# Score products in four groups of 32 array columns in place of two groups of 64

## The diff under test

Each score product of 64 array columns becomes two of 32: the same operands and the same PSUM places, cut at 32 columns of the stationary operand. The products that add the mask of the diagonal in the first two pairs are cut in the same way. Nothing else differs; `P` is 64 and `VW` is 32.

```diff
-                    for e in range(2):
-                        last = mm(bank[P * e:P * e + P, at:at + n], qa[:, 2 * p + e, P * j:P * j + P],
+                    for g in range(4):
+                        e, q0 = divmod(VW * g, P)
+                        last = mm(bank[VW * g:VW * g + VW, at:at + n], qa[:, 2 * p + e, P * j + q0:P * j + q0 + VW],
                                   ka[:, 2 * p + e, k0:k0 + n], start=at == 0 or not ends, stop=not ends)
...
-                    for e in range(2):
-                        last = mm(places[P * e:P * e + P, :, :], ident_b[:, 0:P],
+                    for g in range(4):
+                        q0 = VW * g % P
+                        last = mm(places[VW * g:VW * g + VW, :, :], ident_b[:, q0:q0 + VW],
                                   later_own[:, :].unsqueeze(1).broadcast_to([128, len(ends), P]),
                                   start=False, stop=True)
...
-                    for e in range(2):
-                        k0 = 128 * i + P * e
-                        last = mm(banks_of_second[BANK_OF[n]][P * e:P * e + P, at:at + count], ka[:, h, k0:k0 + P],
+                    for g in range(4):
+                        k0 = 128 * i + VW * g
+                        last = mm(banks_of_second[BANK_OF[n]][VW * g:VW * g + VW, at:at + count], ka[:, h, k0:k0 + VW],
                                   qa[:, h, q0:q0 + count], start=True, stop=True)
```

## What the kernel has to compute

```python
qkv = jnp.einsum('bsd,ndh->bnsh', x, W_qkv)          # x is layer-normed
q, k, v = jnp.split(qkv, 3, axis=-1)
attn = jnp.einsum('bnqh,bnkh->bnqk', q, k) * scale
mask = -1e10 * (1.0 - jnp.tril(jnp.ones((S, S))))
attn = softmax(attn + mask, axis=-1)
out = jnp.einsum('bnqk,bnkh->bnqh', attn, v)
out = jnp.einsum('bds,nhd->bsd', out.reshape(B, -1, S), W_out)
```

## Where the time went without the edit

| what | number |
|---|---|
| time, median of 3 runs | 111.13 us (110.07 to 113.34) |
| the profiled execution's own time | 111.93 us |
| its span on the slowest core (core 4); the 8 cores | 110.2 us; 107.2 to 110.2 us |
| PE busy, matmuls | 96.6 us (88%), 1114 |
| PEld busy (weight loads) | 58.5 us |
| DVE / ACT / POOL busy | 74.8 / 58.4 / 54.4 us |
| PE, DVE, ACT busy from 75 to 85 us | 9.59, 4.93, 5.34 of 10 us |
| PE, DVE, ACT busy from 85 to 95 us | 9.43, 1.16, 7.99 of 10 us |
| chain that ended last: PE | 63% of the span |

### One profiled run, no edit

How to read it: one execution, slowest core, us unless ns; L and a number is a source line. 1 busy time by engine, 2 the same in 40 slices (tenths; PEclk the granted TensorE clock), 3 DMA queues, 4 the chain that set the end, 5 groups by cost and what they waited for, 6 DMA issues and landing times.

```text
span 110.2 us, 3016 instructions; the slowest of 8 cores (107.2 to 110.2 us)
## 1 busy us (share of the span) xinstructions
PE 96.6 (88%) x1114; PEld 58.5 (53%) x1114; DVE 74.8 (68%) x228; ACT 58.4 (53%) x114; POOL 54.4 (49%) x158
## 2 busy tenths in 40 slices
PE   4998996989499897999996999987999989799960
PEld 4997463245136552364644545545444734499750
DVE  5884498998396989997897698896831120373651
ACT  4013472340293796656786466784656996302530
POOL 6679089952203423935755155585493453305020
PEclk9999999999966999999999999999999999999999
DMA  2975424554533320000000000000000000000002
GB/s 62 191 228 145 70 59 139 180 167 137 118 118 115 91 70 6 0 8 0 1 7 0 2 3 6 2 0 7 1 0 6 2 0 0 6 0 0 6 0 95
DMA packets 4545, 5.64 MB, mean 51 GB/s; under 512 B 1100, under 2 KB 2876, under 8 KB 4532
## 3 DMA queue, kind: packets, MB, share of 16 engines
q1 hardware_dynamic: 4028, 4.68, 16.1%
q10 hardware_dynamic: 504, 0.79, 2.2%
HBM read 2.07 MB, written 0.26 MB: 21 GB/s over the span
## 4 chain that ended last, share of the span: by engine, by line
PE 63%; ACT 8%; SPq 8%; issue 7%; DMA 6%; DVE 5%; POOL 1%; ACTq 0%; POOLq 0%; DVEq 0%
PE acc L1108 16%; PE scores L1140 13%; PE scores L1005 9%; SPq L403 8%; PE shared L942 7%; DMA ka<-k_parts 6%; PE scores L942 4%; PE shared L1117 4%; ACT probs L670 3%; DVE masked_scores L810 2%; PE acc L1055 2%; DVE part_max L778 1%; ACT oT L661 1%; PE scores L957 1%; PE scores L1204 1%
## 5 line engine op out<-in xcount | busy, mean ns | idle before, releaser
L670 ACT ACTIVATE probs<-scores 128x512 f32<-128x512 f32 x72 | 39.5, 598 | 18.4 <-PE scores L1140 18.2
L549 POOL TENSOR_SCALAR_AFFINE_SELECT probs<-probs 128x128 f32<-128x128 f32 (+1 forms) x72 | 20.0, 284 | 29.2 <-ACT probs L670 29.0
L1005 PE MATMUL scores<-ka,qa 128*64 128x512 bf16 (+3 forms) x192 | 27.6, 337 | 4.1 <-DMA ka<-k_parts 1.6
L1140 PE MATMUL scores<-qa,ka 128*64 128x512 bf16 (+7 forms) x256 | 27.6, 295 | 0.0
L1108 PE MATMUL acc<-probs,va 128*32 128x512 f32 (+7 forms) x256 | 19.4, 413 | 0.4 <-ACT probs L670 0.4
L1140 PEld LDWEIGHTS scores<-qa,ka 128*64 128x64 bf16 x256 | 12.3, 110 | 9.5 <-ACT probs L670 5.8
L1005 PEld LDWEIGHTS scores<-ka,qa 128*64 128x64 bf16 x192 | 10.1, 112 | 12.3 <-issue 4.1
L803 DVE TENSOR_REDUCE first_max<-scores 128x1 f32<-128x512 f32 x24 | 15.1, 683 | 1.3 <-PE scores L1005 1.1
L778 DVE TENSOR_REDUCE part_max<-scores 128x1 f32<-128x512 f32 (+1 forms) x18 | 11.5, 685 | 4.1 <-PE scores L1005 1.9
L810 DVE CUSTOM_DVE_ANT_0 masked_scores<-scores,later_keys 128x512 bf16<-128x512 f32 (+3 forms) x24 | 11.7, 487 | 2.6 <-PE scores L1005 2.6
L810 DVE CUSTOM_DVE_ANT_0 masked_scores<-scores,later_keys,first_max 128x512 bf16<-128x512 f32 (+3 forms) x24 | 13.1, 548 | 0.2
(11 more groups left out here) (155 smaller groups left out, 127.0 us busy)
## 6 DMA issues: line engine op xcount, KB each, us to landing
ka<-k_parts SPq DMA_DIRECT2D x9, 96.0 KB
ka<-k_parts ACTq DMA_DIRECT2D x5, 128.0 KB
qa<-q_parts SPq DMA_DIRECT2D x9, 64.0 KB
x<-x_keys SPq DMA_DIRECT2D x2, 256.0 KB, 3.6
ka<-k_parts SPq DMA_DIRECT2D x4, 128.0 KB
qa<-q_parts SPq DMA_DIRECT2D x9, 48.0 KB
wr<-w_rest SPq DMA_DIRECT2D x1, 256.0 KB
x<-x_own SPq DMA_DIRECT2D x1, 256.0 KB, 5.3
```

The source lines that it names most:

```text
L549: g.affine_select(out=cols, in_=cols, compare_op=ALU.is_ge, fill=0.0, base=OWN, pattern=[[0, len(places)], [1, P]], channel_multiplier=-1) ...
L670: s.activation(probs[:, n % PSLOTS, :], banks_of_second[BANK_OF[n]][:, :], ACT.Exp, scale=SCALE).then_inc(exp_done, 1)
L1005: last = mm(bank[P * e:P * e + P, at:at + n], qa[:, 2 * p + e, P * j:P * j + P], ka[:, 2 * p + e, k0:k0 + n], start=at == 0 or not ends, s ...
L1140: last = mm(banks_of_second[BANK_OF[n]][P * e:P * e + P, at:at + count], ka[:, h, k0:k0 + P], qa[:, h, q0:q0 + count], start=True, stop=True)
```

## Timing with the edit

Faster: a run takes 2.7% less time than it did.

The changed kernel takes 0.9728 of the time before, with a 95% interval of 0.966 to 0.9796: 111.13 x 0.9728 = 108.1 us, faster by 2.7%. The median of all its runs is 109.26 us (107.58 to 117.95).

What follows compares the result with a forecast made beforehand. TensorE was taken to bound the main loop. Some 18 AV stretches at 0.16 us save 2.9 us, new switches add 1.9 us, net about 1 us less: 110.0 us, range 107.8 to 113.2.

Steps and rivals of the forecast that it cites:

- the reason given for it: Around AV sets in the main loop: the change removes the change of array shape, 2.9 us over some 18 stretches.
- the cost of a pair of switches: Into and out of an AV set on TensorE: about 0.09 + 0.05 + 0.02 = 0.16 us.
- The 0.09 us ahead of a set: From the last score chunk to the AV set: 0.31 us instead of 0.22, the excess being switch.
- the 0.02 us on the chunk behind it: Score chunk after an AV set: costs 0.24 us, against 0.22 for a usual chunk.
- The 0.05 us at the end of the set: AV set holds the array 1.00 us; each further full set in one run costs 0.95 us.
- what is added: Six transposes and three output products in the loop become switches: nine times 0.16 us plus lost overlap, 1.9 us.
- Most is won after 78 us, where no transposes stand: Late main loop, where VectorE has little left to do: most of the net gain of about 1 us.
- the doubled products are free: Score chunks: sixteen short pairs issue in 0.28 us, 17.5 ns each, so eight fit in 0.22 us.
- The strongest way to slower: Some 130 score chunks: four bf16 streams below full rate, 0.27 us instead of 0.22, ending at 117 us; slower chance 0.21.

## Looking back

### Why the prediction came out on the right side, and too small

**Main cause.** The change took away the switches of array shape around the AV sets, 0.25 us for each of some 18 stretches of AV. From the chunk before a set to the second chunk after it took 1.55 us before and 1.30 after; over the first ten sets the difference was 0.25 to 0.31 us each. With only the chunk ahead of each set put back to 64 columns, the loop, timed on core 0 from a product ahead of the first set to the last output product, went from 55.25 us to 58.41, beyond the 57.68 of the kernel before. The direction, and the reason given for it, were right: the kernel takes 0.9728 of its time, 108.1 us, where 110.0 was forecast with a range of 107.8 to 113.2. The size was not: about 1 us less was forecast, and 3.0 us came. Its chance for faster by over 2%, which is what happened, was 0.27, with 0.52 on within 2%. That the time still fell into the range is in part luck: the two terms below, at their measured sizes, make 3.4 us in place of 1.0, and only 2.4 us of them arrived in the loop.

**Mis-sized: the cost of a pair of switches.** The prediction put it at 0.16 us and it was 0.25. The 0.09 us ahead of a set and the 0.02 us on the chunk behind it were read well. The 0.05 us at the end of the set was not: it came from the kernel's last sets in one run, where a further full set seemed to cost 0.95 us without any switch. After the change a set costs 0.86 us, so 0.14 us of the 1.00 was switch. The run of sets held a wait that no row of TensorE names. These are, in the kernel before (core 0), that run of three sets, the GpSimd mask that the second of them needs, the weight loads of the second and third, and the read that follows:

```profile
90.48 2.50 PE L1108 MATMUL acc<-probs,va 128*32 128x384 f32 x40
...
91.04 0.29 POOL L549 TENSOR_SCALAR_AFFINE_SELECT probs<-probs 128x128 f32<-128x128 f32 x1 [0.78 <-ACT probs L670]
...
91.45 1.05 PEld L1108 LDWEIGHTS acc<-probs,va 128*32 128x32 f32 x24 [0.16 <-issue]
...
93.04 0.66 ACT L664 ACTIVATE oT<-acc 128x256 f32<-128x256 f32 x2 [1.57 <-PE acc L1108]
```

and after:

```profile
87.58 2.64 PE L1110 MATMUL acc<-probs,va 128*32 128x384 f32 x40
...
88.28 0.29 POOL L549 TENSOR_SCALAR_AFFINE_SELECT probs<-probs 128x128 f32<-128x128 f32 x1 [0.52 <-ACT probs L670]
88.69 1.05 PEld L1110 LDWEIGHTS acc<-probs,va 128*32 128x32 f32 x24 [0.30 <-issue]
...
90.28 0.66 ACT L664 ACTIVATE oT<-acc 128x256 f32<-128x256 f32 x2 [1.58 <-PE acc L1110]
```

The kernel has the second set wait for this mask. Its weights are loaded 0.12 us after the mask ends in both kernels (91.33 to 91.45, 88.57 to 88.69), and from the end of the mask to the read it is 1.71 us in both, though in the changed kernel the run itself is longer (2.64 us against 2.50). So the length of this run holds a wait and is no price of a set.

**Mis-sized: what is added.** The prediction charged 1.9 us for six transposes and three output products that became odd shapes. The six transposes cost 0.80 us: so much came back when they took 32 columns as well (around the transpose itself 0.28 us for one that meets a busy TensorE, and 0.14 for one that TensorE waits for; longer waits behind them took a part). An output product costs 0.09 us more to the next chunk (0.96 us before, 1.05 after), so three cost about 0.3. Together 1.1 us. Both missed terms made the forecast too small.

**Wrong: where the gain arises.** "Most is won after 78 us, where no transposes stand" failed. The output products cut the loop into four stretches of five sets each. The first two, up to 73 us in the kernel before, hold all but the last of the transposes, and they gained 0.95 and 0.81 us. The two after them gained 0.37 and 0.30. There waits took gain back. The last transpose, which met no wait before, waits 0.36 us for the split maxima. It stands at 80.36 us before and at 78.03 after (core 0):

```profile
80.36 0.22 PE L1021 MATMUL shared<-ident_b,max_parts 128*64 128x128 bf16 x1
```

```profile
78.03 0.22 PE L1023 MATMUL shared<-ident_b,max_parts 128*64 128x128 bf16 x1 [0.36 <-POOL max_parts L539]
```

The third output product waits 0.43 us for ScalarE's copy in place of 0.18. The weight loads behind the mask in the last run of sets wait 0.30 us in place of 0.16. So ScalarE and GpSimd hold up this part too, though TensorE was 94% busy from 85 to 95 us before.

The sum closes only roughly: 18 x 0.25 = 4.5 us taken away, less 1.1 added, is 3.4 us, and 2.4 us arrived in the loop. The three waits grew by 0.36, 0.25 and 0.14 us. But two earlier transposes waited about 0.25 us less for their maxima (0.19 and 0.20 us in place of 0.44), and no score chunk follows the last run of sets, so there only the switch ahead of it could be saved. Half a microsecond or more of this sum stays open, and the part of the 2.7% that lies outside the loop was not traced.

**Right: the doubled products are free.** A chunk of eight or four products in four groups starts 0.22 us after the one before, as it did in two groups. The strongest way to slower, four bf16 streams that don't run at full rate, did not come about: that same 0.22 us is 512 columns at 2.4 GHz.

The Trainium skill (TensorEngine Tiling (Array Packing), Key Properties) says that changing the tiling mode drains the engine, and that different tiles load weights and multiply in parallel. The traces agree with both: with only the second pass in 32 columns, the chunks of the two passes start 0.33 us apart in place of 0.22, and a transpose in the shape of the scores hides beside them (two chunks with it between take 0.44 us, as without it).

### What to carry to other kernels

Where products of different array shapes alternate on a busy TensorE, read the distance between starts on both sides of each change. The excess over the columns streamed is the price of the switch, and one common shape won it back here even at twice the number of products. Take over the small products too: one odd transpose between equal chunks cost more than a chunk (0.28 us against 0.22). Price a piece of work from a run in which nothing else ends a wait: a long run of records with no idle time shown can still hold a wait for another engine.

### What was not expected of the hardware

- A change between 64 and 32 columns costs about 0.11 us in either direction between bf16 products (0.33 us in place of 0.22). Around f32 sets next to 64-column scores the pair cost 0.25 us; why it is not 0.22 stays open.
- Four groups of bf16 stream 512 columns in 0.22 us, the same as two groups: twice the products and twice the weight loads added no time that the starts show.
- In one shape an f32 set of 512 columns costs 0.86 us, four times a bf16 chunk; the next bf16 chunk follows with no gap that the starts show.
